# Graph, mixer and expert block: neighbour rows by accumulating scatter, expert choice for four tiles at once, bias matmuls over 128 rows

**Profile.** One profiled execution on the slowest core, in us unless ns is written; L12 is line 12 of the kernel. 1 busy time (PEld: TensorE's weight loads), 2 busy tenths in 40 slices (PEclk: granted clock), 3 DMA queues, 4 the chain that ended last, 5 costly groups with the idle time before them and its releaser, 6 DMA issues. The chain is left out here.

```text
span 2982.8 us, 50928 instructions
## 1 busy us (share of the span) xinstructions
PE 2645.1 (89%) x13418; PEld 2131.9 (71%) x13418; DVE 1802.5 (60%) x4729; ACT 1294.5 (43%) x2480; POOL 1682.9 (56%) x2004
## 2 busy tenths in 40 slices
PE   6999999999999998579998778898848989899998
PEld 5888888888888887456666656666636666666666
DVE  4544544444454443465555455554649999999997
ACT  3333333333333333226666236665235555555553
POOL 3434433443443442557776547775657777777773
PEclk9999999999999999789999889999879999999999
DMA  4232132122213212537776447775453433333331
GB/s 131 61 94 66 55 96 69 55 75 84 61 56 95 69 55 56 146 103 223 208 209 196 142 133 211 209 205 173 117 125 113 117 115 115 114 114 113 113 114 42
DMA packets 188324, 346.75 MB, mean 116 GB/s; under 512 B 97823, under 2 KB 97887, under 8 KB 185506
## 3 DMA queue, kind: packets, MB, share of 16 engines
q1 hardware_dynamic: 119139, 317.69, 35.4%
q0 software_dynamic: 69120, 28.32, 4.6%
HBM read 215.17 MB, written 179.30 MB: 132 GB/s over the span
## 5 line engine op out<-in xcount | busy, mean ns | idle before, releaser
L556 DVE SCALAR_TENSOR_TENSOR a_ztl<-a_ring,a_zb,a_zth 128x500 fp32r<-128x500 f32 x160 | 116.3, 737 | 349.2 <-ACT a_zth L473 349.2
L87 PE MATMUL l_pp<-w_self_h,l_hth 128*125 128x512 f32 x640 | 269.6, 421 | 60.0 <-DVE l_htl L899 50.6
L860 POOL DMA_INDIRECT l_zin<-kept_z,l_index x160 | 220.7, 1379 | 165.4 <-issue 158.6
L899 DVE TENSOR_TENSOR l_htl<-l_pt,l_hth 128x500 fp32r<-128x500 f32 x160 | 108.5, 678 | 286.9 <-ACT l_hth L928 285.2
L89 PE MATMUL a_ring<-a_xth,a_w_lo 128*128 128x500 f32 x640 | 254.6, 398 | 0.0
L87 PE MATMUL a_ring<-a_xth,a_w_hi 128*128 128x500 f32 x640 | 249.7, 390 | 4.4 <-issue 4.4
L89 PE MATMUL l_pp<-w_self_h,l_htl 128*125 128x512 f32 x640 | 253.4, 396 | 0.0
L88 PE MATMUL l_pp<-w_self_l,l_hth 128*125 128x512 f32 x640 | 253.0, 395 | 0.0
L88 PE MATMUL a_ring<-a_xtl,a_w_hi 128*128 128x500 f32 x640 | 249.4, 390 | 0.0
L568 DVE TENSOR_TENSOR a_half<-a_ring,a_gz 125x256 f32<-125x256 f32 x320 | 135.6, 424 | 165.7 <-ACT a_gz L495 161.1
L473 ACT ACTIVATE a_zth<-a_ring,a_zb 128x500 fp32r<-128x500 f32 x160 | 106.2, 676 | 229.6 <-PE a_ring L89 229.6
(11 more groups left out here) (241 smaller groups left out, 8516.5 us busy)
## 6 DMA issues: line engine op xcount, KB each, us to landing
l_pin<-kept_p SPq DMA_DIRECT2D x80, 448.0 KB
kept_h<-l_h SPq DMA_DIRECT2D x80, 448.0 KB
kept_p<-l_pout SPq DMA_DIRECT2D x80, 448.0 KB
a_x<-in_x SPq DMA_DIRECT2D x20, 896.0 KB
kept_h<-a_xn SPq DMA_DIRECT2D x40, 448.0 KB
kept_p<-a_pout SPq DMA_DIRECT2D x40, 448.0 KB
kept_phi_q<-a_phq SPq DMA_DIRECT2D x40, 448.0 KB
d_pin<-kept_p SPq DMA_DIRECT2D x40, 448.0 KB
```

Of the source, the lines that this page charges most:

```text
L87: pe.matmul(out, a_hi, b_hi, start=first, stop=False)
L556: dve.scalar_tensor_tensor(zt[1][:, m, :], ring[m][:, 0:GT], zb[:, i, m:m + 1], zt[0][:, m, :].bitcast(F32), ALU.add, ALU.subtract).then_i ...
L860: pool.indirect_dma_start(out=zin[:, j, :], out_offset=None, in_=k.z[:, :], in_offset=bass.IndirectOffsetOnAxis(ap=index[:, j:j + 1], axis=0),
L899: dve.tensor_tensor(ht[1][:, r, :, :].rearrange("p c t -> p (c t)"), pt[r][:, 0:GT], ht[0][:, r, :, :].rearrange("p c t -> p (c t)").bitca ...
```

**Timings so far.**

| | value |
|---|---|
| time, median of three runs | 2989.3 us |
| the profiled execution: its time, its span | 2984.51 us, 2982.8 us |
| TensorE matmul busy | 2645.1 us, 89% of the span |
| VectorE busy | 1802.5 us, 60% |
| ScalarE busy | 1294.5 us, 43% |
| GpSimd busy | 1682.9 us, 56% |
| DMA moved | 346.75 MB, mean 116 GB/s |
| granted TensorE clock, mean | 0.965 of full speed |

**Reference program.**

```python
xn = layernorm(x)
# graph part, three layers; deg = max(number of edges into a node, 1)
h = xn
for l in range(3):
    h_neigh = segment_sum(h[src], dst, n) / deg
    r = relu(h @ W_self[l] + h_neigh @ W_neigh[l] + b[l])
    h = r / max(norm(r), 1e-12)
# mixer, 8 heads of 64: phi(z) = ((z @ G1) * (z @ G2) / 8) ** 2
q, k, v = gamma_q * (xn @ Wq + bq) + beta_q, gamma_k * (xn @ Wk + bk) + beta_k, xn @ Wv + bv
mix = (phi(q) @ (phi(k).T @ v)) / (phi(q) @ phi(k).sum(0) + 1e-6) @ Wp + bp
x = x + h + mix
# experts: 8, of which each row takes 2
y = layernorm(x)
gate = softmax(y @ Wg); topv, topi = top_k(gate, 2); topv /= topv.sum() + 1e-6
scores = zeros(8) with topv at topi
out = x + sum over e of scores[e] * (gelu(y @ W1[e] + b1[e]) @ W2[e] + b2[e])
```

**Modification.** The neighbour rows are no longer stored and gathered: a scatter with an addition puts them straight into the product p in DRAM, whose array has E more rows for the slots that are not the last of their run. The products carry their bias when they are stored. Some instructions move between engines. In pass d the choice of experts, after the top values and their indices, runs once for four tiles, with a ring of eight tiles and a pipeline that ends four steps later; the operands of the bias matmuls have 128 rows, of which the added ones are zero or meet zeros.

```diff
--- before.py
+++ after.py
@@ build_pass_a: the projection's rows leave with the first bias added, by VectorE; no slot map
-        absent, no_dst = w.sb("absent", [PT, N // PT], I32), w.sb("no_dst", [1, 2])
+        no_dst = w.sb("no_dst", [1, 2])
-            sp.dma_start(k.slot_map[0:N, :].rearrange("(p q) o -> p (q o)", p=PT), absent[:, :]).then_inc(fills_out, 16)
-                for j in range(J):
-                    act.wait_ge(p1_full, J * g + j + 1)
...
-                    act.activation(pout[:, j, :], ring[j][0:PT, :], ACT.Copy).then_inc(p1_done, 1)
+            def bias_rows(g, j0):
+                for j in range(j0, j0 + 2):
+                    dve.wait_ge(p1_full, J * g + j + 1)
...
+                    dve.tensor_tensor(pout[:, j, :], ring[j][0:PT, :], k.bias[0:PT, 0, :], ALU.add).then_inc(p1_done, 1)
+                if not is_last(g):
+                    norm_stats(g + 1)
+                bias_rows(g, 0)
                 if not is_last(g):
                     norm(g + 1)
+                bias_rows(g, 2)
@@ build_neighbours: sync, gpsimd
-                if ok(s):
-                    sp.wait_ge(z_done, s + 1)
-                    alone(sp, w.sp_waited)
-                    for a, b in ((0, PA), (PA, PT)):
-                        sp.dma_start(k.z[bass.ds(s * PT + a, b - a), :], z[a:b, j % 2, :]).then_inc(z_out[j % 2], 16)
-                n = s + 2
-                if ok(n):
-                    pool.wait_ge(split_hi, n + 1)
-                    need(pool, sum_full, n - 1)
-                    pool.tensor_tensor(split[1][:, j % 2, :], got[:, n, :], split[0][:, j % 2, :].bitcast(F32), ALU.subtract).then_inc(split_lo, 1)
-                n = s + 3
-                if l == 0 and ok(n):
-                    pool.indirect_dma_start(out=k.slot_map[:, :], in_offset=None, in_=k.slot_rows[:, n, 1:2],
-                                            out_offset=bass.IndirectOffsetOnAxis(ap=k.slot_rows[:, n, 0:1], axis=0)).then_inc(slot_out, 16)
+                n, q = s, j % 2
+                if ok(n):
+                    pool.wait_ge(z_done, n + 1)
+                    pool.indirect_dma_start(out=k.ps[l][:, :], in_offset=None, in_=z[:, q, :], compute_op=ALU.add,
+                                            out_offset=bass.IndirectOffsetOnAxis(ap=k.rows[:, n:n + 1], axis=0)).then_inc(z_out[q], 16)
@@ build_neighbours: scalar, vector
+                q = j % 2
+                if ok(s):
+                    act.wait_ge(z_full, s + 1)
+                    need(act, z_out[q], 16 * ((s - q) // 2))
+                    act.activation(z[:, q, :], pz[q][0:PT, :], ACT.Identity, scale=k.rdeg[:, s:s + 1]).then_inc(z_done, 1)
...
+                    dve.wait_ge(split_hi, m + 1)
+                    need(dve, sum_full, m - 1)
+                    dve.tensor_tensor(split[1][:, q, :], got[:, m, :], split[0][:, q, :].bitcast(F32), ALU.subtract).then_inc(split_lo, 1)
...
-                    dve.scalar_tensor_tensor(z[:, q, :], pz[q][0:PT, :], k.rdeg[:, bass.ds(s, 1)], k.bias[0:PT, l, :], ALU.mult, ALU.add).then_inc(z_done, 1)
@@ build_layer: no gather (tensor_copy of the index, indirect DMA), no prefill; pin is reloaded after h
-                n, jn = s + SUM, (j + SUM) % J
-                if ok(n) and jn % 2 == 1 and ok(n + J):
-                    sp.wait_ge(sum_done, n + 1)
-                    alone(sp, w.sp_waited)
-                    load_pair(sp, pin, k.ps[l - 1], group(n, jn) + 1, jn - 1, p_in[jn // 2])
                 n, jn = s + NORM, (j + NORM) % J
                 if ok(n) and jn % 2 == 1:
                     sp.wait_ge(h_done, n + 1)
                     alone(sp, w.sp_waited)
+                    if ok(n + J):
+                        load_pair(sp, pin, k.ps[l - 1], group(n, jn) + 1, jn - 1, p_in[jn // 2])
                     store_pair(sp, k.hs[l], h, group(n, jn), jn - 1, h_out[jn // 2])
...
-                    dve.tensor_tensor(rows[:, jn, :], pin[:, jn, :], zin[:, jn, :], ALU.add).then_inc(sum_done, 1)
-                    dve.wait_ge(sum_done, n + 1)
-                    dve.scalar_tensor_tensor(junk[:, :], rows[:, jn, :], 0.0, rows[:, jn, :], ALU.max, ALU.mult,
+                    dve.scalar_tensor_tensor(junk[:, jn % 2, :], pin[:, jn, :], 0.0, pin[:, jn, :], ALU.max, ALU.mult,
                                              accum_out=ss[:, jn:jn + 1]).then_inc(ss_done, 1)
...
+                if ok(s):
+                    dve.wait_ge(p_full, s + 1)
+                    need(dve, p_out[j // 2], 32 * group(s, j))
+                    dve.tensor_tensor(pout[:, j, :], pp[j % 2][0:PT, :], k.bias[0:PT, l, :], ALU.add).then_inc(p_done, 1)
-                act.activation(zin[:, j, :], k.bias[0:PT, l - 1, :], ACT.Copy).then_inc(prefilled, 1)
-                    act.activation(pout[:, j, :], pp[j % 2][0:PT, :], ACT.Copy).then_inc(p_done, 1)
@@ build_pass_d: no gather, no prefill, no add of zin on GpSimd; a ring of U = 8 tiles; bias operands of 128 rows
+    U = 2 * J
+    SCORE = 3 * J
-        b1_raw, b1 = w.sb("b1_raw", [2 * S, FG]), w.sb("b1", [2 * S, FG], F32R)
-        bp = w.sb("bp", [2 * S, D], F32R)
-        one_raw, one = w.sb("one_raw", [2 * S, PT]), w.sb("one", [2 * S, PT], F32R)
+        b1_raw, b1 = w.sb("b1_raw", [P, FG]), w.sb("b1", [P, FG], F32R)
+        bp = w.sb("bp", [P, D], F32R)
+        one_raw, one = w.sb("one_raw", [P, PT]), w.sb("one", [P, PT], F32R)
-            tile_steps(eng, body, -6, NT + 4, G)
+            tile_steps(eng, body, -6, NT + U, NT // U, per=U)
-                    mm = pe.matmul(b_w2[0:PT, :], st[0:3 * S, HC * PT:(HC + 1) * PT], w2[0:3 * S, HC, :], start=False, stop=True)
+                    mm = pe.matmul(b_w2[0:PT, :], st[:, HC * PT:(HC + 1) * PT], w2[:, HC, :], start=False, stop=True)
-                pool.tensor_tensor(pin[:, jn, :], pin[:, jn, :], zin[:, jn, :], ALU.add).then_inc(sum_done, 1)
@@ build_pass_d: scalar
-                    act.activation(th[:, :], gap[:, :], ACT.Tanh, scale=0.5).then_inc(tanh_done, 1)
-                    act.activation(act_hid[:, :], b_w1[0:PT, 0:FE], ACT.Gelu).then_inc(gelu_done, 1)
+                    act.activation(sh[:, jn, 0:FE], b_w1[0:PT, 0:FE], ACT.Gelu).then_inc(gelu_done, 1)
+                    if jn % J == J - 1:
...
+                        act.activation(th[:, :, :], gap[:, jn - (J - 1):jn + 1, :], ACT.Tanh, scale=0.5).then_inc(tanh_done, J)
@@ build_pass_d: vector; max, gap, max_index stay per tile, what follows runs once for four tiles
+                gate = ok(n) and jn % J == J - 1
+                four = slice(jn - (J - 1), jn + 1)
+                wide = [PT, J, NE]
-                    dve.tensor_scalar(is_first[:, :], expert[:, :], top_f[:, 0:1], None, ALU.is_equal).then_inc(score_step, 1)
+                    for which, of in ((0, is_first), (1, is_second)):
+                        dve.tensor_tensor(of[:, :, :], expert[:, :].unsqueeze(1).broadcast_to(wide), top_f[:, :, which].unsqueeze(2).broadcast_to(wide),
+                                          ALU.is_equal).then_inc(score_step, 1)
-                    dve.scalar_tensor_tensor(chosen[:, :], expert[:, :], top_f[:, 1:2], is_first[:, :], ALU.is_equal, ALU.add).then_inc(score_step, 1)
+                    dve.tensor_tensor(chosen[:, :, :], is_first[:, :, :], is_second[:, :, :], ALU.add).then_inc(score_step, 1)
-                    dve.scalar_tensor_tensor(ex[:, :], th[:, :], 1.0, gap_inv[:, :], ALU.add, ALU.mult,
-                                             accum_out=ex_sum[:, :]).then_inc(score_step, 1)
+                    dve.scalar_tensor_tensor(ex[:, :, :], th[:, :, :], 1.0, gap_inv[:, :, :], ALU.add, ALU.mult).then_inc(score_step, 1)
-                    dve.scalar_tensor_tensor(sh[:, r, FE:FG], ex[:, :], 1.0, chosen[:, :], ALU.mult, ALU.mult, accum_out=top_sum[:, :]).then_inc(score_step, 1)
+                    dve.tensor_tensor(sh[:, four, FE:FG], ex[:, :, :], chosen[:, :, :], ALU.mult).then_inc(score_step, 1)
-                    dve.tensor_copy(sh[:, r, FE:FH].rearrange("p (a e) -> p a e", e=S)[:, 1:3, 0:NE],
-                                    sh[:, r, FE:FG].unsqueeze(1).broadcast_to([PT, 2, NE])).then_inc(sh_done, 1)
+                    dve.tensor_reduce(ex_sum[:, :], ex[:, :, :], AX.X, ALU.add).then_inc(score_step, 1)
+                    dve.tensor_copy(sh[:, four, FE:FH].rearrange("p t (a e) -> p t a e", e=S)[:, :, 1:3, 0:NE],
+                                    sh[:, four, FE:FG].unsqueeze(2).broadcast_to([PT, J, 2, NE])).then_inc(copied, J)
+                    dve.tensor_reduce(top_sum[:, :], sh[:, four, FE:FG], AX.X, ALU.add).then_inc(score_step, SCORE - 9)
@@ build
-    k.ps = [dram(f"p{l}", [N, D]) for l in range(3)]
+    k.ps = [dram(f"p{l}", [N + E, D]) for l in range(3)]
-    k.z = dram("z", [E, D])
-    k.slot_map = dram("slot_map", [N + E, 1], I32)
```

More of the change, by code:

```diff
@@ L65, in alone, with tile_steps @@
     eng.sem_inc(waited, 1)
-def tile_steps(eng, body, first, end, groups, peeled=2):
-    for s in range(first, peeled * J):
```

(112 more changed lines are left out.)

137 lines of the change are left out of this document (55 added, 82 removed).

**Outcome.** The edit saved 4.8% of the run time.

The kernel after the change takes 2844.54 us (median of four runs, 2843.36 to 2848.94), the kernel before 2988.16 us beside it: ratio 0.9521, 95% interval 0.9504 to 0.9537, or 143.6 us less. The forecast was 2877 us with a range of 2810 to 2945.

A forecast was written before the change was run, and what follows sets the result against it. VectorE was taken to bound the last pass, TensorE the first; layer-pass TensorE waits were to shrink. Last pass, tail, layers, gatherless starts, neighbours: 2989 - 72 + 8 - 45 - 8 + 5 = 2877 us, range 2810 to 2945.

The forecast's parts named there:

- Layer passes, 45 us forecast: Layer passes: TensorE waits 59 us over 160 tiles; a shorter chain to l_htl was to save 45 us of it.
- Neighbour passes, 5 us forecast: Neighbour passes: the scatter replaces the store and its last landing is waited for, 5 us more in all.
- the strongest risk: Neighbour passes: two-buffer scatter landing in 15 us, 7.5 us per tile, 174 us added, 3051 us; slower overall given 0.06.
- 4.6 us each: Neighbour passes before the change: time per tile, read from 13 tiles between 1700 and 1760 us.
- Pass d, 64 us forecast with the tail: Last pass: 72 us less over 80 tiles from choosing once for four tiles, against 8 us more in the tail.
- VectorE falls to 7.3 us: Last pass: VectorE's work per tile drops from 9.08 us to 7.3 us or lower with the batched choice.
- TensorE with 8.38 us becomes the bound: Last pass: TensorE's 8.38 us per tile then sets the pace, 8.4 us per tile, 0.9 us less.
- The gathers and adds that GpSimd loses were not the bound: Last pass: removing this GpSimd work was given no gain of its own.
- The tail, 8 us more forecast: End of the last pass: a pipeline four steps deeper was estimated to add 8 us.
- the start without a gather: Each of the three passes behind a neighbour pass begins without a gather, an estimated 8 us saved together.
- Pass a stays bound by TensorE and unchanged: First pass: TensorE busy 1011.76 us of 1040, so no change in time was expected.

**Why the prediction held, and which steps missed.**

The kernel became 143.6 us faster where 111 us (2989 to 2877) were forecast. The main cause is that the gather left GpSimd in the two layer passes: they fell from 332.9 and 334.1 to 274.3 and 273.5 us, 119 us together, and with the gather alone put back they take 333.6 and 332.0 us again and the kernel 2957.75 us, 113 us more. Pass d gave another 103 us, and the neighbour passes took back 79. That the total came near is luck: two misses of about 74 us, one each way, cancelled. The rest of the difference between forecast and measurement is in pass d, which gave 39 us more than forecast.

- **Layer passes, 45 us forecast, 119 measured: the term was mis-sized.** The step read TensorE's idle time, 0.37 us per tile, as the most that could be gained. But a tile took 3.9 us and takes 3.2 us now. Part of the wait was inside the busy time: between 1400 and 1600 us, at the full granted clock in both kernels, TensorE was busy 180.54 us for 825 instructions before and is busy all 200 us for 999 now, 3.5 and 3.2 us per tile. The bound before was not named either. It was GpSimd, which per tile did a copy of 0.18 us, sat 1.00 us ahead of the indirect DMA, issued it in 1.38 us, and did two tiny instructions of 0.37 and 0.84 us: 3.8 us in one queue, though its busy share in a layer pass was only 219.20 us of 333. TensorE's wait for VectorE was the far end of a chain that began there. That ScalarE's prefill made the chain long, as I first thought from the trace, is refuted: in the kernel before, with the prefill's wait moved a step back, the time stayed at 2988.58 us.
- **Neighbour passes, 5 us forecast, 79 measured: this step failed.** The prediction's sum took the scatter for a store and gave weight to its last landing alone. The mechanism stood only in what it named as the strongest risk: two buffers, and a landing of 15 us, so 7.5 us per tile. A landing took 8.8 us. Two tiles then take about 8.8 + 0.7 us for z + some 0.4 us up to the issue, 4.95 us per tile, and the trace has 4.9 to 5.0 us in the three passes. The risk was also priced from a wrong tile time: "4.6 us each" came from a stretch, 1700 to 1760 us, that runs past the last tile of its pass, at 1748.4 us. In the kernel before a tile took 3.7 us in two of the passes and 3.8 us in the third. The growth from there to 5.0 us, over 60 tiles, is 74 of the 79 us; counted from 4.6 us it would have been 21. With four buffers for z in place of two the kernel takes 2762.18 us, 82 us less, and a neighbour pass 101 to 103 us. Work moved between engines was not the reason, as all of it was still there.
- **Pass d, 64 us forecast with the tail, 103 measured.** That VectorE bounds it and that the choice is the costly part of VectorE's work was right in direction: undoing the choice alone costs 47 us in the pass and 43.7 us in time. "VectorE falls to 7.3 us" per tile failed. It is busy 292.67 us for 37 tiles between 2400 and 2700 us, 7.9 us each, since part of what the small instructions cost was not theirs. "TensorE with 8.38 us becomes the bound" failed in its size, and whether TensorE became the bound stays open: it does its work in 7.7 us (283.32 us for the same 37 tiles), and a tile takes 8.1 us. The 8.38 us held the price of bias matmuls of 64 and 96 rows, which the prediction left out altogether: put back, they cost 29.6 us. "The gathers and adds that GpSimd loses were not the bound" failed as an argument that they bring nothing: with those and ScalarE's prefill out and all else of pass d as before, the pass fell from 798.3 to 753.4 us. Of these 44.9 us some 39 are one copy on 16 elements, which went from 0.65 to 0.16 us in each of 80 tiles.
- **The tail, 8 us more forecast:** the pass outside its steady tiles takes 694.9 - 80 x 8.11 = 46 us, against 798.3 - 80 x 9.30 = 54 us before. No growth is seen; the start without a gather lies in the same figure, so what the longer pipeline costs by itself stays open.
- **Pass a stays bound by TensorE and unchanged:** right, +2.1 us up to the first gather.

What the small instructions cost is seen by setting VectorE beside GpSimd. In the kernel before (start, duration):

```profile
2507.71 1.28 POOL L1234 TENSOR_TENSOR d_pin<-d_pin,d_zin 125x512 f32<-125x512 f32 x1
2508.09 0.93 DVE L1472 SCALAR_TENSOR_TENSOR d_chosen<-d_expert,d_top_f,d_is_first 125x8 f32<-125x8 f32 x1
...
2508.96 1.31 POOL L1242 TENSOR_TENSOR d_xh<-d_xin,d_h 125x512 f32<-125x512 f32 x1
...
2509.62 0.67 DVE L1485 SCALAR_TENSOR_TENSOR d_sh<-d_ex,d_chosen 125x8 f32<-125x8 f32 x1
```

And in the kernel after, another pair:

```profile
2508.48 1.41 POOL L1184 TENSOR_TENSOR d_xh<-d_xin,d_h 125x512 f32<-125x512 f32 x1
2508.64 1.27 DVE L1413 SCALAR_TENSOR_TENSOR d_shift<-d_mv,d_rstd 125x1 f32<-125x1 f32 x1
```

The first instruction on 8 elements ends with GpSimd's add: 2509.02 us against 2508.99. So do the next, 2510.29 against 2510.27, and the one after the change, 2509.91 against 2509.89. It is no chance: in the records between 2400 and 2700 us of the kernel before, each of the three small instructions (the two above and the copy on 16 elements) ends within 0.06 us of a wide one of GpSimd in all 32 tiles, each with a partner of its own, and GpSimd has three wide ones per tile. After the change the rows of the same kind are:

```profile
L1413 DVE SCALAR_TENSOR_TENSOR d_shift<-d_mv,d_rstd 125x1 f32<-125x1 f32 x37 | 20.0, 542 | 0.0
L1444 DVE TENSOR_SCALAR d_den_eps<-d_den 125x8 f32<-125x8 f32 x36 | 19.5, 540 | 0.0
L1405 DVE TENSOR_TENSOR d_is_second<-d_expert,d_top_f 125x32 f32<-125x32 f32 x10 | 11.0, 1100 | 0.0
L1405 DVE TENSOR_TENSOR d_is_first<-d_expert,d_top_f 125x32 f32<-125x32 f32 x10 | 10.7, 1069 | 0.0
```

Here the choice's sum on 32 elements takes 0.18 us, but the instruction on one element, 0.11 us before, takes 1.26 us in the 13 of its 37 records that end with a wide one of GpSimd, 0.15 us in the others and 0.54 us in the mean. The wait moved on to the next instruction that meets a wide one of GpSimd; what batching the choice saved is less than its rows said. The Trainium skill, page "SBUF — State Buffer", section "Who interferes with whom", says that a VectorE instruction with two SBUF inputs contends with a GpSimd instruction that reads SBUF. By that rule the small instruction waits for the wide one, and the traces agree for all three pairs shown, which have that form. The copy and d_den_eps, with one SBUF input each, end with a wide one of GpSimd too: the copy in all the tiles seen, d_den_eps in 14 of 36.

**What to carry to other kernels.**

An engine at 66% busy can be the bound when its queue holds indirect DMAs: add the idle marked "issue" and the issue itself to its work, and compare the sum with the tile. Before a store is turned into an accumulating scatter, count how many may be in flight against its landing time; here two more buffers were worth 82 us. Where a tiny VectorE instruction has a large duration, compare its end with GpSimd's: if they fall together, batching the tiny instruction saves less than its row says, and taking the wide one off GpSimd may save as much. Before a stretch is divided by its tiles, look where the pass ends: 4.6 us for a tile of 3.7 us hid most of what the scatter could cost.

**What the runs showed of the hardware.**

- An indirect DMA on GpSimd takes about 1.0 us ahead of it that waits for nothing the profile shows, where a copy on the same engine makes its index, and then 1.38 us for the issue. For the gathers of neighbours 1 in the kernel after, which have no such copy, that idle time is 0.3 us from the second gather on. The accumulating scatter's issue is longer, 1.99 us in the median.
- The accumulating scatter of 125 rows of 2 KB lands in 8.8 us in the median (9.3 us with four buffers), the plain gather of as many rows in 5.7 us in the kernel before and 6.7 us in the kernel after.
- Between matmuls of 512 columns that start 0.23 us apart over 128 rows, the step from 96 to 64 rows takes 0.33 us, the step back to 128 rows 0.42 us and the one after it 0.34 us; the step from 128 to 96 rows takes 0.24 us. The Trainium skill, page "TensorEngine Tiling (Array Packing)", section "Key Properties", says that a change of the tiling mode drains the engine. By that rule time is lost going to 64 rows and back, and the trace agrees with 0.10 and 0.19 us more at these two steps; the 0.11 us more at the step behind them are between two matmuls of 128 rows.
- What the bias rows were worth depended on how the choice is made: 31.1 us in pass d with the choice for four tiles, 11.4 us with the choice by tile.
- Left open: whether VectorE or TensorE holds pass d after the change. VectorE is busy 292.67 us of 300 and TensorE 283.32. With the bias matmuls over 64 and 96 rows TensorE is busy 8.3 us in a tile and the pass 31 us longer, but 8.3 us is more than the 8.1 us of a tile, so this does not decide it. No run took work from VectorE alone.
